# An eight-core state-space and expert layer: three operations of the opening phase at other engines or places

**Profiler page.** How to read it: one execution, slowest core, us unless ns; L and a number is a source line. 1 busy time by engine, 2 the same in 40 slices (tenths; PEclk the granted TensorE clock), 3 DMA queues, 4 the chain that set the end, 5 groups by cost and what they waited for, 6 DMA issues and landing times.

```text
span 151.3 us, 2627 instructions; the slowest of 8 cores (150.2 to 151.3 us)
## 1 busy us (share of the span) xinstructions
PE 107.9 (71%) x481; PEld 65.4 (43%) x481; DVE 130.5 (86%) x311; ACT 91.6 (61%) x223; POOL 91.0 (60%) x88
## 2 busy tenths in 40 slices
PE   5889889996695055025494539548999999999960
PEld 1334323331220011004392336536558778879950
DVE  2488977989999899999999999998899989487862
ACT  3029549296999977956648575546458973432450
POOL 4307430379999996899999999999503000020042
PEclk9999999998555555555558955999999999999996
DMA  2830006999993599980000036870000000000002
GB/s 69 189 119 0 2 9 66 153 390 310 271 375 128 127 302 398 260 232 0 0 2 0 0 44 61 64 110 6 2 0 0 0 4 2 0 0 4 0 4 69
DMA packets 6684, 14.27 MB, mean 94 GB/s; under 512 B 470, under 2 KB 4566, under 8 KB 5644
## 3 DMA queue, kind: packets, MB, share of 16 engines
q1 hardware_dynamic: 6668, 14.11, 36.1%
HBM read 13.75 MB, written 0.36 MB: 93 GB/s over the span
## 4 chain that ended last, share of the span: by engine, by line
PE 31%; issue 23%; POOL 20%; DVE 15%; ACT 5%; DMA 2%; POOLq 1%; DVEq 1%; ACTq 0%; SPq 0%
PE HT L933 9%; POOL db L552 8%; PE G L945 7%; POOL db_last L552 4%; DVE db L1164 3%; PE Y L769 3%; PE CB L945 3%; POOL db L523 3%; PE HT L819 2%; PE HT L827 2%; POOL hc L536 2%; DVE hs L1181 2%; POOL db L520 2%; DMA gates<-tap_line 2%; PE G L813 1%
## 5 line engine op out<-in xcount | busy, mean ns | idle before, releaser
L769 PE MATMUL Y<-fw,hc 128*128 128x128 f32 x128 | 24.0, 330 | 12.6 <-POOL hc L536 9.2
L552 POOL TENSOR_TENSOR db<-dtu,b_bc 128x768 f32<-128x768 f32 x16 | 28.9, 1834 | 1.7 <-DVE dtu L1129 1.7
L769 PEld LDWEIGHTS Y<-fw,hc 128*128 128x128 f32 x128 | 19.0, 173 | 17.4 <-issue 16.2
L523 POOL TENSOR_TENSOR db<-dtu,b_bc 128x1024 f32<-128x1024 f32 x8 | 18.8, 2354 | 0.8 <-DMA b_bc<-b_rows 0.8
L933 PE MATMUL HT<-xn1T,w_sb 128*128 128x384 f32 (+1 forms) x64 | 16.5, 383 | 0.1
L1181 DVE TENSOR_TENSOR_SCAN hs<-HT,db 128x770 f32<-128x770 f32 x8 | 14.0, 1751 | 0.3 <-POOL hc L536 0.3
L1181 DVE TENSOR_TENSOR_SCAN hs<-G,db 128x770 f32<-128x770 f32 x8 | 14.0, 1749 | 0.2 <-POOL hc L536 0.2
L520 POOL TENSOR_TENSOR db<-dtu,b_bc 128x512 f32<-128x512 f32 x8 | 10.1, 1267 | 6.7 <-DMA b_bc<-b_rows 6.7
L727 ACT ACTIVATE hT<-HT 128x384 f32<-128x384 f32 x16 | 7.9, 491 | 9.0 <-PE HT L933 8.9
L945 PE MATMUL G<-w_sb,hT 128*128 128x128 f32 x96 | 12.8, 278 | 0.0
L463 POOL TENSOR_TENSOR rs_r<-rs_r,neg_half 128x3 f32<-128x3 f32 (+1 forms) x2 | 1.4, 708 | 18.8 <-DVE rs_r L987 18.8
(11 more groups left out here) (198 smaller groups left out, 260.4 us busy)
## 6 DMA issues: line engine op xcount, KB each, us to landing
b_bc<-b_rows SPq DMA_DIRECT2D x6, 1024.0 KB, 10.0
w_sb<-w SPq DMA_DIRECT2D x2, 1024.0 KB, 19.6
b_bc<-b_rows SPq DMA_DIRECT2D x4, 256.0 KB, 6.0
b_bc<-b_rows SPq DMA_DIRECT2D x2, 512.0 KB, 7.8
trow<-c_rows SPq DMA_DIRECT2D x4, 192.0 KB, 6.7
rw<-rest_w SPq DMA_DIRECT2D x1, 513.5 KB, 6.7
dtu<-c_rows SPq DMA_DIRECT2D x1, 512.0 KB, 10.4
u_own<-c_rows SPq DMA_DIRECT2D x1, 512.0 KB, 15.2
```

The costliest lines, as they stand in the source:

```text
L523: last = gp.tensor_tensor(halves(big(db, s)), halves(dtu[BEFORE][:, :]), b_bc[:, s * T:(s + 1) * T].unsqueeze(1).to_broadcast([P, H, T]), ...
L552: gp.tensor_tensor(halves(flat_db(n))[:, :, 1:], of_sub(dtu[OWN], j), part(b_bc[:, s * T:(s + 1) * T], j).unsqueeze(1).to_broadcast([P, H, ...
L769: return mm(dst, src, first("ident"), start=start, stop=stop, is_transpose=True)
```

**Timings so far.**

| what | value |
|---|---|
| time, median of 3 runs (lowest, highest) | 152.73 us (152.62, 159.05) |
| profiled execution, span of the slowest core | 151.3 us |
| spans of the eight cores | 150.2 to 151.3 us |
| TensorE busy | 107.9 us (71%) |
| VectorE (DVE) busy | 130.5 us (86%) |
| ScalarE (ACT) busy | 91.6 us (61%) |
| GpSimd (POOL) busy | 91.0 us (60%) |
| first share product on VectorE starts | 30.66 us |
| first scan starts | 64.56 us |
| waits listed for VectorE from 28 to 66 us | 0.5 and 0.3 us |

**Reference program.**

```
xn = rmsnorm(layernorm(x)) * norm_scale
u, z = split(xn @ in_proj_w + in_proj_b)          # 256 channels each
u = silu(conv4(u) + conv_bias)
dt = clip(softplus((u @ dt_in_w + dt_in_b) @ dt_out_w + dt_out_b + dt_bias), 0.001, 0.1)
b = tanh(u @ b_proj_w + b_proj_b);  c = tanh(u @ c_proj_w + c_proj_b)   # 16 states
h_t = exp(dt * a) * h_(t-1) + (dt * u) * b;   y = sum_s h * c + u * d
x = x + layernorm(xn0 + (y * silu(z)) @ out_proj_w + out_proj_b)
x = x + layernorm(top-2 of 8 experts, relu(x W1) W2)
```

**Patch.** The product dt*u of the before block's first half moves from VectorE to GpSimd, behind GpSimd's x0b addition. VectorE, instead of ScalarE, copies the rank part of the before block out of PSUM, ahead of the statistics of the output weights; for the own block ScalarE still does it. The subtraction that centres the output weights moves on VectorE from in front of the two dt clips to behind them. The own block's projection waits for the rank copy in addition.

```diff
@@ -508,6 +508,9 @@
             pool.wait_ge(out_centered, 1)
             gp.tensor_tensor(tiles(x0b[:, :]), tiles(x0b[:, :]),
                              rest("bout").unsqueeze(1).to_broadcast([P, TT, d_model]), ALU.add).then_inc(x0b_ready, 1)
+            pool.wait_ge(dt_ready, 1)
+            pool.wait_ge(u2_ready, 1)
+            gp.tensor_tensor(half(dtu[BEFORE], 0), half(dt, 0), half(u2[BEFORE], 0), ALU.mult).then_inc(dtu_first, 1)
             for s in range(states):
                 if s == 11:
                     left_of_c()
@@ -572,8 +575,9 @@
                 act.wait_ge(rcb_done, c + 1)
                 if c:
                     act.wait_ge(dtx_done, H * c)
-                ac.activation(dtr[0:rank, :], GB[0:rank, :], ACT.Identity,
-                              bias=rest("bias_rcb")[0:rank, :]).then_inc(rank_taken, 1)
+                if c:
+                    ac.activation(dtr[0:rank, :], GB[0:rank, :], ACT.Identity,
+                                  bias=rest("bias_rcb")[0:rank, :]).then_inc(rank_taken, 1)
                 ac.activation(bcT[c][B_AT:P, :], GB[B_AT:P, :], ACT.Tanh,
                               bias=rest("bias_rcb")[B_AT:P, :]).then_inc(bc_taken, 1)
 
@@ -808,6 +812,7 @@
                 pe.wait_ge(w_ready, 1)
                 if c:
                     pe.wait_ge(bc_taken, c)
+                    pe.wait_ge(rank_taken, c)
                 for h in range(H):
                     pe.wait_ge(u2_ready, H * c + h + 1)
                     last = mm(GB[:, :], rest("w_rcb", h * P, P), half(u2[c], h), start=h == 0, stop=h == H - 1)
@@ -1099,27 +1104,32 @@
                 for k in range(H + 1):
                     last = ve.bn_aggr(mv_w[:, 2 * k:2 * k + 2], st_w[:, 6 * k:6 * k + 6])
                 last.then_inc(out_means, 1)
+
+            def subtract_out():
+                rows = [rest("wout", h * d_model, d_model) for h in range(H)] + [rest("bout")]
                 dve.wait_ge(out_means, 1)
                 for k, row in enumerate(rows):
                     last = ve.tensor_scalar(row, row, mv_w[:, 2 * k:2 * k + 1], 0.25 if k < H else 1.0,
                                             ALU.subtract, ALU.mult)
                 last.then_inc(out_centered, 1)
 
-            center_out()
-
             def later_of(h):
 
                 dve.wait_ge(dt_ready, h + 1)
                 ve.tensor_tensor_scan(later[:, h * (T + 1) + 1:(h + 1) * (T + 1)], dt_at(BEFORE, h), zeros[:, :],
                                       0.0, ALU.add, ALU.max).then_inc(later_ready, 1)
 
+            dve.wait_ge(rcb_done, 1)
+            ve.tensor_scalar(dtr[0:rank, :], GB[0:rank, :], rest("bias_rcb")[0:rank, :], 1.0, ALU.add,
+                             ALU.mult).then_inc(rank_taken, 1)
+            center_out()
             clip_dt(BEFORE, 0)
             clip_dt(BEFORE, 1)
+            subtract_out()
             exp_times(BEFORE, 0)
             dt_of(BEFORE, 0)
             later_of(0)
             exp_times(BEFORE, 1)
-            ve.tensor_tensor(half(dtu[BEFORE], 0), half(dt, 0), half(u2[BEFORE], 0), ALU.mult).then_inc(dtu_first, 1)
             dt_of(BEFORE, 1)
             later_of(1)
             ve.tensor_tensor(half(dtu[BEFORE], 1), dt_at(BEFORE, 1), half(u2[BEFORE], 1), ALU.mult).then_inc(dtu_ready, 1)
```

**Outcome.** Change in run time: +1.6%.

| | before | after |
|---|---|---|
| median of 6 executions | 152.94 us | 155.76 us |
| lowest | 152.56 us | 154.57 us |
| ratio, 95% interval | | 1.0155 [1.0099, 1.0211] |
| profiled execution, its own time | - | 155.25 us |
| span of its slowest core | 151.3 us | 153.7 us |

What follows compares the result with a forecast made beforehand. The prediction took a chain of hand-overs, rank copy to first share product, to bound the opening phase. It summed -0.35 us for dt*u and 0 to 0.1 for the rank copy to about -0.3: 152.4 us, range 151.8 to 153.0.

Steps and rivals of the forecast that it cites:

- GpSimd is idle until its first product and takes the 1.27 us for nothing: Opening phase: dt*u of the first half, moved to GpSimd, was claimed to cost nothing there before its first product.
- worth nothing either way: Output weights' subtraction, 0.68 us: left a wait of 0.71, fits the wait of 0.84 before the first square; no effect claimed.
- The gain of 0.35 us for taking dt*u off VectorE: Dt of the second half could start at 27.8 instead of 28.14, bringing the first share product 0.35 us earlier.
- The rank copy: Before the first clip: VectorE's copy out of PSUM gains nothing itself; dt may come 0 to 0.1 us later.
- tanh and the broadcast of B come earlier: ScalarE's tanh of B about 0.7 us earlier, with B's store and broadcast; the share product stays held by VectorE's chain.
- the 6.66 us wait for the broadcast: GpSimd's first product waits 6.66 us for B's broadcast and would start near 28.3 instead of 29.0.
- The reasons given for a slower outcome: Shared PSUM bank and pushed-back weight statistics make all that follows 0.5 us later, 153.2 us; slower by over 2%: chance 0.01.
- VectorE and ScalarE reading one PSUM bank: VectorE's rank copy and ScalarE's tanh slow each other; part of the 153.2 us case, no chance of its own.
- The weight statistics running into the clips: Pushed-back output weight statistics delay VectorE's dt clips; part of the 0.5 us later, 153.2 us case, no own chance.
- That GpSimd and VectorE may meet: In the scans of the later phases, small losses were called possible where both engines meet; no size given.
- the start's difference is passed on nearly whole: From the first share product to the first scan VectorE has almost no idle time, so the start's gain carries through.

**Why the prediction was wrong.**

The forecast was 152.4 us (151.8 to 153.0), 0.3 us less than before. The median is 155.76 us against 152.94; by the means without the three executions over 159 us, 155.34 against 152.97, the kernel is slower by a ratio of 1.0155 [1.0099, 1.0211].

The main cause: VectorE's steps of dt read two operands from SBUF, GpSimd's additions and products read SBUF too, and when they overlap the one that started second is held until the first is through. The change put GpSimd's operations beside three such steps (both steps on the square, and dt of the second half), which grew from 0.69, 0.67 and 0.70 us to 1.71, 1.70 and 1.50, all on the chain to the first share product. The stretch from the first clip to the first share product went from 9.03 to 11.54 us; with the first of the two squares that these steps read placed in PSUM instead of SBUF, and nothing else altered in the changed kernel, it fell to 8.66 us and the median span from 152.6 to 149.7 us (before the change 150.5).

Point by point:

- "GpSimd is idle until its first product and takes the 1.27 us for nothing" is the step that failed. GpSimd was idle, but its reading of SBUF was not free of VectorE's: its dt*u started 0.10 us behind VectorE's running sum over dt and zeros, waited for it (2.19 us instead of 1.27), then held the second step on the square, and the first product with B held dt of the second half. With this move alone the kernel lost 1.49 us in the stretch and 1.55 us of span.
- That the subtraction of the output weights is "worth nothing either way" failed by the same oversight. Its own 0.67 us did fit into the wait, but GpSimd's x0b addition hangs on it and moved along, from beside the clips, which work in PSUM, to beside the first step on the square. With this move alone: 1.02 us in the stretch, 0.9 us of span. The prediction asked what VectorE does in that gap and not what the semaphore behind it releases.
- The gain of 0.35 us for taking dt*u off VectorE was right in size: with the collisions gone the stretch took 8.66 us, against 9.03 in the kernel before and 8.99 in the kernel before with the same square in PSUM.
- The rank copy: forecast 0 to 0.1 us later, measured 0.08 (2.10 to 2.18 us), the copy itself 0.74 us. That tanh and the broadcast of B come earlier gained nothing visible, as forecast; the 6.66 us wait for the broadcast that it read was that of the slowest core, on the other core quoted below GpSimd's wait ended with VectorE's dt*u.
- The reasons given for a slower outcome were the wrong ones. VectorE and ScalarE reading one PSUM bank: the two took 0.74 and 0.68 us side by side, and with the rank copy alone the median span grew by only 0.2 us, where the first clip came 0.36 us later because the weights' centring then stood whole in front of it. The weight statistics running into the clips: in the changed kernel VectorE was done with them and still waited 0.42 us for TensorE before the first clip. That GpSimd and VectorE may meet was named, but for the scans and without a size; there nothing changed (37.81 us from the first long to the first short scan, before and after).
- That the start's difference is passed on nearly whole held: 33.90 us from first share product to first scan before and after, and 0.5 of the 2.6 us came back only from the first short scan on.

The sign was in the trace before, on another core than the slowest. Timeline of core 0 of the kernel before:

```profile
27.08 0.69 DVE L1048 SCALAR_TENSOR_TENSOR G<-early 128x512 f32<-128x512 f32 x1
...
27.31 1.58 POOL L520 TENSOR_TENSOR db<-dtu,b_bc 128x512 f32<-128x512 f32 x1 [6.02 <-DVE dtu L1122]
```

GpSimd's first product (line 520), 1.27 us on the slowest core, took 1.58 us here (1.46 to 1.58 on seven of the eight cores), where it started 0.23 us behind dt of the second half (line 1048); on the slowest core it started 0.16 us after that step had ended, beside a running sum that reads one input from PSUM (1.22 us). Two lengths of one operation in one execution point to a collision.

The Trainium skill, "SBUF — State Buffer", section "Who interferes with whom", states that a VectorE instruction with two SBUF inputs contends with a GpSimd instruction that reads SBUF, and that "Issue order, not op shape, decides who blocks". The traces here agree: 1.71 us with x0b ahead, 0.70 us with one operand in PSUM, and with VectorE's running sum ahead it was GpSimd that took 2.19 instead of 1.27 us.

What stays open: from the first short scan to the end the kernel after is 0.5 us shorter than before. The part behind the last scan (25.07 to 24.83 us) was also 24.82 us with the rank copy alone and 24.84 us in the changed kernel with the square in PSUM, and 25.06 to 25.10 us in the four kernels measured without the copy (before; dt*u alone moved; the subtraction alone moved; before with the square in PSUM), so this half goes with the rank copy; by what way was not tried. The other half, from the first to the last short scan, fell from 23.87 to 23.60 us; it was 23.78 with the rank copy alone, 23.73 with dt*u alone and 23.85 with the subtraction alone, and its cause is open too.

**What to carry to other kernels.**

Before work is given to an idle GpSimd, list for its whole length what VectorE does beside it and where each operand lies: here a VectorE operation with two SBUF inputs, on the critical path behind a GpSimd operation of 1.27 us, lost 0.80 to 1.03 us, and one with an input in PSUM nothing. Follow every semaphore behind a moved operation, since what it releases on another engine moves too. If the two must meet, try one input of the VectorE operation in PSUM: here one line turned +2.1 us of span into -0.8.

**What the runs showed of the hardware.**

- The exclusion acts both ways and for several kinds of VectorE operation: a scalar_tensor_tensor of 512 columns took 0.67 to 0.70 us alone and 1.50 to 1.73 behind GpSimd; GpSimd's product of 512 columns took 1.27 us alone, 1.58 behind a scalar_tensor_tensor, 2.19 behind a running sum whose second input is bf16 zeros.
- The inputs decide, not the output: dt of the second half wrote to PSUM throughout, and took 1.50 us with both inputs in SBUF and 0.70 with one in PSUM.
- The held operation is recorded with its waiting inside its length; the idle time and releaser in its line tell only of the time before it started. So no wait is listed at the three steps for what they lost, and only their lengths tell of it.
